# Where the transposed outputs of a sparse attention are read and normalised: per unit on VectorE, or per head after a copy by ScalarE

## The diff under test

ScalarE gets a new function, `take_final`: in slot 0 of a step it copies the transposed outputs and denominators of a unit (4 heads x 9 columns) from PSUM to `FT`, a buffer in SBUF with room for the 8 units of a pair, twice. TensorE waits for this copy (`ft_read`) in the places where it waited for VectorE's product (`o_ready`). VectorE's two operations work on a whole pair at once, in slots 3 and 5 of one step in eight, and after the loop for the last pair.

```diff
--- before.py
+++ after.py
@@ -236,7 +236,8 @@
         dsum = [sb(f"dsum{i}", [P, 4, 64]) for i in range(2)]
         dparts = [sb(f"dparts{i}", [P, 3, 256], BF16) for i in range(4)]
         mh = [sb(f"mh{i}", [P, 2, P], BF16) for i in range(2)]
-        rden = sb("rden", [P, HPI])
+        rden = sb("rden", [P, QT, HPI])
+        FT = [sb(f"FT{i}", [P, QT, HPI, VW]) for i in range(2)]
 
         lg = sb("lg", [P, TILES, EXPERTS])
         r8a = sb("r8a", [P, TILES, EXPERTS])
@@ -296,8 +297,8 @@
             sem("dparts_ready"), sem("dparts_stored"))
         mx_read, mt_ready, mrow_ready = sem("mx_read"), sem("mt_ready"), sem("mrow_ready")
         key_step, bias_step, mx_step = sem("key_step"), sem("bias_step"), sem("mx_step")
-        st_ready, prob_ready, pv_step, ot_ready, ft_ready, fin_step, o_ready = (
-            sem("st_ready"), sem("prob_ready"), sem("pv_step"), sem("ot_ready"), sem("ft_ready"), sem("fin_step"), sem("o_ready"))
+        st_ready, prob_ready, pv_step, ot_ready, ft_ready, ft_read, fin_step, o_ready = (
+            sem("st_ready"), sem("prob_ready"), sem("pv_step"), sem("ot_ready"), sem("ft_ready"), sem("ft_read"), sem("fin_step"), sem("o_ready"))
         res_ready, out_stored = sem("res_ready"), sem("out_stored")
 
 
@@ -896,6 +897,14 @@
                     act.wait_ge(ft_ready, j - 1)
                 act.copy(OT[j % 2][:, :], PS[:, 6, 0:P]).then_inc(ot_ready, 1)
 
+            def take_final(j):
+                pair, qt = UNITS[j]
+                act.wait_ge(ft_ready, j + 1)
+                if pair >= 2:
+                    act.wait_ge(o_ready, pair - 1)
+                act.copy(FT[pair % 2][:, qt, :, :],
+                         PS[:, 7, 128:256].rearrange("p (h c) -> p h c", h=HPI)[:, :, 0:VW]).then_inc(ft_read, 1)
+
             def mrows(j):
                 pair, qt = UNITS[j]
                 act.wait_ge(mt_ready, j + 1)
@@ -905,8 +914,9 @@
                     act.copy(QS[pair % 2][r:r + M_ROWS, :, par, qt * P:(qt + 1) * P], mt[r:r + M_ROWS, :, :]
                              ).then_inc(mrow_ready, 1)
 
-            for j in range(-AHEAD, NU + LAG_PV):
+            for j in range(-AHEAD, NU + LAG_OUT + 1):
                 u, m = j - LAG_PV, j - LAG_MAX
+                u = u if u < NU else -1
                 items = list(enumerate(max_items(UNITS[m][1]))) if 0 <= m < NU else []
                 for r in range(SLOTS8):
                     due = share(items, 6, r)
@@ -922,13 +932,15 @@
                         mrows(j - LAG_ROWS)
                     if r == 1 and j + AHEAD < NU:
                         expk(j + AHEAD)
+                    if r == 0 and 0 <= j - LAG_OUT - 1:
+                        take_final(j - LAG_OUT - 1)
                 if u >= 0:
                     take_output(u)
             act.wait_ge(ot_ready, NU)
             act.wait_ge(mrow_ready, 2 * NU)
             act.wait_ge(prob_ready, KB_BASE[NU])
             act.wait_ge(key_ready, NU)
-            act.wait_ge(ft_ready, NU)
+            act.wait_ge(ft_read, NU)
 
             act.wait_ge(xn_ready, TILES * 4)
             for g in range(GROUPS):
@@ -1205,7 +1217,7 @@
                     pe.wait_ge(mrow_ready, 2 * j)
                 if j >= LAG_ROWS:
 
-                    pe.wait_ge(o_ready, j - 2)
+                    pe.wait_ge(ft_read, j - 2)
                 mt = PS[:, 7, 0:P].bitcast(BF16).rearrange("p (a q) -> p a q", a=2)
                 for a in range(2):
                     ins = pe.transpose(mt[:, a, :], mh[j % 2][:, a, :], ident_b[:, :])
@@ -1244,7 +1256,7 @@
 
                 pe.wait_ge(mrow_ready, 2 * min(j + 3, NU))
                 if j >= 1:
-                    pe.wait_ge(o_ready, j)
+                    pe.wait_ge(ft_read, j)
                 pe.transpose(PS[:, 7, 128:256], OT[j % 2][:, :], ident[:, :]).then_inc(ft_ready, 1)
 
             for j in range(-AHEAD, NU + LAG_OUT):
@@ -1275,7 +1287,7 @@
             pe.wait_ge(ft_ready, NU)
             pe.wait_ge(expk_ready, NU)
             pe.wait_ge(mx_read, MX_BASE[NU])
-            pe.wait_ge(o_ready, NU)
+            pe.wait_ge(ft_read, NU)
 
             for g in range(GROUPS):
                 transposes(3, g)
@@ -1551,18 +1563,17 @@
                                                    ALU.add, ALU.max, mx[j % 2][:, h:h + 1])
                 ins.then_inc(mx_read, 1)
 
-            def outputs(j, part):
-                pair, qt = UNITS[j]
-                ft = PS[:, 7, 128:256].rearrange("p (h c) -> p h c", h=HPI)
+            def outputs(pair, part):
+                s = pair % 2
                 if part == 0:
-                    dve.wait_ge(ft_ready, j + 1)
-                    if j:
-                        dve.wait_ge(o_ready, j)
-                    dve.reciprocal(rden[:, :], ft[:, :, HD]).then_inc(fin_step, 1)
+                    dve.wait_ge(ft_read, QT * (pair + 1))
+                    if pair:
+                        dve.wait_ge(o_ready, pair)
+                    dve.reciprocal(rden[:, :, :], FT[s][:, :, :, HD]).then_inc(fin_step, 1)
                 else:
-                    dve.wait_ge(fin_step, j + 1)
-                    dve.tensor_tensor(OALL[:, pair, qt, :].rearrange("p (h d) -> p h d", h=HPI), ft[:, :, 0:HD],
-                                      rden[:, :].unsqueeze(2).to_broadcast([P, HPI, HD]), ALU.mult).then_inc(o_ready, 1)
+                    dve.wait_ge(fin_step, pair + 1)
+                    dve.tensor_tensor(OALL[:, pair, :, :].rearrange("p t (h d) -> p t h d", h=HPI), FT[s][:, :, :, 0:HD],
+                                      rden[:, :, :].unsqueeze(3).to_broadcast([P, QT, HPI, HD]), ALU.mult).then_inc(o_ready, 1)
 
             for j in range(NU + LAG_OUT + 1):
                 m = j - LAG_MAX
@@ -1570,11 +1581,14 @@
                 for r in range(SLOTS8):
                     if j < NU:
                         top(j, r)
-                    if r in (0, 1) and j >= LAG_OUT + 1:
-                        outputs(j - LAG_OUT - 1, r)
+                    done = j - LAG_OUT - QT - 1
+                    if r in (3, 5) and done >= 0 and done % QT == 0:
+                        outputs(done // QT, (r - 3) // 2)
                     for i, item in share(items, 6, r):
                         row_max(m, i, *item)
-            dve.wait_ge(o_ready, NU)
+            outputs(PAIRS - 1, 0)
+            outputs(PAIRS - 1, 1)
+            dve.wait_ge(o_ready, PAIRS)
 
 
             dve.wait_ge(sg_ready, 2 * TILES)
```

## What the kernel has to compute

```python
_, top_idx = jax.lax.top_k(imp_sel, k_limit)
...
bias = jnp.where(sel, jnp.array(0.0, q.dtype), min_val)
scores = jnp.einsum('bhqd,bhkd->bhqk', q, k) / jnp.sqrt(jnp.array(hd, q.dtype)) + bias
attn = jax.nn.softmax(scores, axis=-1)
o = jnp.einsum('bhqk,bhkd->bhqd', attn, v)
o = jnp.transpose(o, (0, 2, 1, 3)).reshape(B, T, C)
g_o = jax.nn.sigmoid(x @ W_go.T)
return o * g_o @ W_o.T
```

## The kernel as it stood

| | before |
|---|---|
| median of 3 runs | 994.93 us (992.51 to 997.26) |
| the profiled execution, its own time | 996.77 us |
| its span in the trace | 994.9 us |
| busy share of the span: TensorE (PE), VectorE (DVE), ScalarE (ACT), GpSimd (POOL) | 73%, 69%, 46%, 36% |
| mean granted TensorE clock over the span | 0.859 |
| chain that ended last, by engine | DVE 36%, PE 27%, issue 9%, ACT 5%, POOL 4% |
| in it: VectorE top-key operations L1539 and L1537, row maxima L1550 | 14%, 8%, 7% |
| in it: VectorE reciprocal L1561 | 1% |

### Profiler output for the unedited kernel

One profiled execution on the slowest core, in us unless ns is written; L12 is line 12 of the kernel. 1 busy time (PEld: TensorE's weight loads), 2 busy tenths in 40 slices (PEclk: granted clock), 3 DMA queues, 4 the chain that ended last, 5 costly groups with the idle time before them and its releaser, 6 DMA issues.

```text
span 994.9 us, 18455 instructions
## 1 busy us (share of the span) xinstructions
PE 725.2 (73%) x6282; PEld 412.7 (41%) x6361; DVE 684.4 (69%) x1956; ACT 462.2 (46%) x940; POOL 361.1 (36%) x697
## 2 busy tenths in 40 slices
PE   6853599178248888889788898887897896536980
PEld 4742476134014334344343343443443445424750
DVE  3467021156699898998998999989989936761211
ACT  4320021735426666667576576666675672101210
POOL 3004100502554454545444544454455410061005
PEclk9955599578579999999999898999999996557995
DMA  8400200224920012030030020300300000002013
GB/s 265 176 1 27 71 27 20 88 91 132 286 34 2 1 33 38 1 69 2 2 68 2 9 62 1 58 13 2 69 2 1 2 2 1 1 32 73 21 29 84
DMA packets 43575, 47.19 MB, mean 47 GB/s; under 512 B 4525, under 2 KB 35093, under 8 KB 43350
## 3 DMA queue, kind: packets, MB, share of 16 engines
q1 hardware_dynamic: 41430, 41.75, 16.1%
q0 software_dynamic: 2048, 4.20, 1.4%
HBM read 25.78 MB, written 18.84 MB: 45 GB/s over the span
## 4 chain that ended last, share of the span: by engine, by line
DVE 36%; PE 27%; issue 9%; ACT 5%; POOL 4%; DMA 1%; SPq 0%; POOLq 0%; DVEq 0%; ACTq 0%; PEldq 0%
PE PS L945 25%; DVE arena L1539 14%; DVE top L1537 8%; DVE larger L1550 7%; POOL XS L590 2%; POOL XN L596 1%; ACT GAIN L891 1%; PE PS L976 1%; DVE arena L1395 1%; PE PS L1248 1%; DVE XN L1322 1%; ACT arena L833 1%; DVE arena L1487 1%; DVE rden L1561 1%; DVE arena L1485 1%
## 5 line engine op out<-in xcount | busy, mean ns | idle before, releaser
L883 ACT ACTIVATE arena<-PS 128x512 f32<-128x512 f32 x288 | 169.2, 596 | 83.9 <-PE PS L945 80.7
L1537 DVE MAX8 top<-arena 128x8 f32<-128x1024 f32 (+7 forms) x256 | 194.4, 760 | 16.9 <-POOLq L635 8.0
L945 PE MATMUL PS<-arena 128*128 128x256 bf16 (+7 forms) x896 | 187.8, 292 | 9.9 <-issue 5.3
L1539 DVE MATCH_REPLACE8 arena<-top,arena 128x1024 f32<-128x1024 f32 (+7 forms) x256 | 190.1, 743 | 0.1
L1550 DVE CUSTOM_DVE_ANT_0 larger<-PS,GAIN 128x512 bf16<-128x512 f32 (+7 forms) x256 | 109.6, 452 | 34.3 <-PE PS L945 27.2
L891 ACT ACTIVATE GAIN<-PS 128x512 f32<-128x512 f32 (+4 forms) x176 | 91.3, 519 | 57.5 <-PE PS L945 55.4
L945 PE MATMUL PS<-arena,VA 128*9 128x128 f32 x2304 | 111.0, 280 | 5.5 <-ACT arena L883 5.1
L945 PEld LDWEIGHTS PS<-arena 128*128 128x128 bf16 (+1 forms) x896 | 89.2, 114 | 47.6 <-issue 7.2
L945 PE MATMUL PS<-BIAS,ident_b 128*128 128x512 bf16 (+7 forms) x256 | 68.2, 298 | 32.4 <-DVE mx L1550 32.4
L590 POOL DMA_INDIRECT XS<-XN,pos x32 | 35.9, 1123 | 141.4 <-DVE pos L1414 132.9
L596 POOL DMA_INDIRECT XN<-YS,pos x32 | 30.4, 950 | 154.4 <-SPq L484 145.3
(11 more groups left out here) (163 smaller groups left out, 1224.5 us busy)
## 6 DMA issues: line engine op xcount, KB each, us to landing
arena<-stacks SPq DMA_DIRECT2D x32, 192.0 KB
big<-idx_by_pair SPq DMA_DIRECT2D x32, 128.0 KB, 2.8
stacks<-arena SPq DMA_DIRECT2D x8, 384.0 KB, 2.6
XS<-arena SPq DMA_DIRECT2D x1, 2112.0 KB, 18.8
W1s<-in_L_ffn_W_dram SPq DMA_DIRECT2D x1, 2048.0 KB, 9.6
idx_by_pair<-big SPq DMA_DIRECT2D x4, 512.0 KB, 3.1
stacks<-arena SPq DMA_DIRECT2D x8, 256.0 KB, 3.1
arena<-XS SPq DMA_DIRECT2D x14, 128.0 KB, 2.3
```

The lines of the kernel that those rows point to most:

```text
L883: act.activation(PROB[n % 4], PS[:, 4 + n % 2, :], ACT.Exp, scale=HD ** -0.5).then_inc(prob_ready, 1)
L945: return pe.matmul(out_, lhsT, rhs, start=start, stop=stop, skip_group_check=True)
L1537: dve.max(top8[:, :], kv).then_inc(top_step, 1)
L1539: dve.match_replace(kv, top8[:, :], kv, TAKEN).then_inc(top_step, 1)
```

## On the chip

Run time went up by 0.66%.

| | before | after |
|---|---|---|
| median of 10 runs | 994.04 us (991.38 to 997.26) | 1001.42 us (998.05 to 1003.01) |
| ratio to before | | 1.0066, 95% interval 1.0045 to 1.0087 |
| span of the profiled execution | 994.9 us | 999.4 us |
| mean granted TensorE clock over the span | 0.859 | 0.847 |
| from the first to the last `max` of the selection (start to start) | 536.2 us | 545.6 us |

The kernel became 0.66% slower. The selection, which begins with the first unit (at 267.0 us before, so ahead of the 310 us given above for the loop) and ends with the last, takes 9.3 us longer. The stretch from the last `max` to the end is the same (191.7 and 191.7 us). In this pair of executions the part ahead of the first unit took 4.9 us less after the change, which alters no instruction there; so the spans differ by less than the loop.

A forecast was written before the change was run, and what follows sets the result against it. VectorE was taken as the fullest engine of the unit loop, though not a pure limit: 17 us relief plus perhaps 5 us of waits, 22 us, about two thirds counted, 15 us, less 1 us, giving 981 us, range 969 to 992.

The forecast's parts named there:

- Removing a reciprocal of 165 ns and a product of 180 ns per unit relieves VectorE by 22.1 us, 17 us net: Unit loop, VectorE: 64 x 0.345 = 22.1 us removed, 4.8 us added by eight wide pairs, net relief about 17 us.
- The wide pair costs 0.6 us: VectorE, once per eight units: a wide reciprocal and product estimated at 0.6 us, 4.8 us for all eight pairs.
- TensorE's wait for the product, 27.9 us, should nearly go: TensorE's transposes of the row maxima: 27.9 us in 13 waits behind VectorE's product were to nearly go.
- TensorE runs ahead and VectorE's 22.8 us of waits shrink: Row maxima: with TensorE ahead, part of VectorE's 22.8 us of waits for it was to go, perhaps 5 us.
- The slower side: Head of each step: ScalarE's copy delays exponentials and gain copies, 0.27 us in 64 steps, 17 us; 1001 us; chance 0.04.
- Two thirds of 22 us count, less 1 us for the end of the loop: Whole loop: about 15 us of 22 us counted, as TensorE is 85% busy; less 1 us at the end, 14 us.

## Afterwards

### Why the prediction was wrong

It forecast 981 us, 969 to 992, faster; the kernel went from 994.04 to 1001.42 us.
(A unit is a block of 128 queries of one pair of a sequence and an indexer head. A step is the time from one unit's first `max`, the start of its key selection on VectorE, to the next unit's; a pair has eight units and so eight steps. In the third, TensorE does most of the matmuls of 512 columns from which VectorE takes the row maxima of the pair's largest unit. The granted clock is given as a share of full speed: 1.00 is 2.4 GHz, 0.50 is 1.2 GHz.)

**The main cause of the outcome.** The change takes away a wait of 3.35 us in which TensorE was held for VectorE's product once per pair, in the second step. TensorE then runs ahead, is idle for 2.64 us at the start of its work on the largest unit's row maxima, in the last three pairs for another 1.7 to 1.8 us a little later, and does much of that work, which falls into the third step, at half clock: of its 16 matmuls, 12 to 14 in pairs 2 to 5 and 7 in pairs 6 to 8 show 0.61 to 0.63 us in place of 0.38 us, none before, with a granted clock of 0.62 to 0.67 in that step where it was 1.00. VectorE waits for them, and in pairs 2 to 8 the step grows from 8.5 to 9.2 us to 9.6 to 10.1 us. Over all eight pairs the third steps take 7.9 us more, of the 9.3 us by which the loop grew. With the old wait put back into the changed kernel it took 992.28 us, 0.9993 of before. With the waits left as changed, but TensorE's idle time filled with 224 matmuls that nobody needs, it took 991.93 us, 0.9992 of before. Both bring the time back to that of the kernel before, and the second leaves the order of all other work as changed: it fills time in which TensorE would be idle. About 1 us that the first pair lost came back in neither (65.69 us before, 66.58 and 66.71 us in the two, 66.74 us after the change); why is open.

The Trainium skill, in "TensorE: Matmul & The Clock Gate", section "Why this matters for your kernels", advises against long idle gaps on TensorE between bursts of matmuls, because its throughput then drops in mid-kernel. The runs agree: matmuls at half clock followed gaps of 1.7 to 3.35 us, and with the gaps filled the clock was 1.00 throughout pairs 2 to 7. They add that it matters which matmuls follow. The kernel before had the longer single gap (3.35 us) and a second step at a clock of 0.61 or 0.80, and that step took 8.72 us, as it did at a clock of 1.00 in the run with the gaps filled, because VectorE bounds it. What it cost there was less, 0.4 to 0.7 us of the next step in the three pairs with 0.61.

**Step by step.**

- *Removing a reciprocal of 165 ns and a product of 180 ns per unit relieves VectorE by 22.1 us, 17 us net.* This step failed, and with it the forecast gain. The sum of durations was right, but they were not time that VectorE would get back: with the old wait put back, the changed kernel takes 67.02 us for a pair at its best, the kernel before 67.14 us, which makes an estimated 1 us over eight pairs. A selection operation starts 1.00 us after the `max` before it with the reciprocal in between, and 1.00 us after without. With both operations left out of the kernel before, the VectorE-bound steps stayed at 11.25, 8.72, 10.45 and 7.93 us, and the kernel took 995.69 us, no less than the 992.65 us of the kernel before beside it. The profile after the change had a hint: VectorE's busy time over the whole span fell by only 3.3 us (684.4 to 681.1), where the durations say 16.0; overlapping spans are counted once in it. Before the result, the same could be read from the start times in the kernel before: from a `max` to the load of its result is 1.00 us with a reciprocal between them, and 1.00 us in the next round of the same unit, which has none.
- *The wide pair costs 0.6 us.* It is 0.345 + 0.416 = 0.76 us by duration. In the steps it is 0.21 us more in the seventh and 0.12 us less in the eighth (7.41 and 6.38 us, against 7.20 and 6.50 us in the changed kernel's first pair, which has none). The duration was a fair estimate, and it too was not what VectorE paid.
- *TensorE's wait for the product, 27.9 us, should nearly go.* It went, as forecast. That this is a gain was the second failed step: 23.2 us of it came back as waits for row maxima (23.8 to 47.0 us), and 4.7 us as a wait for GpSimd's biases (which stands in the run with the gaps filled as well, and cost nothing there). In the second step TensorE was early: it came to the wait of the seventh pair at 680.39 us, before VectorE began the step at 681.48. A wait in front of an early engine is only moved by taking it away.
- *TensorE runs ahead and VectorE's 22.8 us of waits shrink.* They grew to 30.4 us after the change; with TensorE's gaps filled they were 21.0 us, so they grew through the clock.
- *The slower side was named as ScalarE's copy delaying the exponentials and gains, at 1001 us.* The time is near 1001.42 us, the cause is not: with all 64 copies (194 ns each) and the old wait the kernel takes as long as before. Nor does its sum give 1001 us: 17 us against 17 us is nothing, and no row stood behind the other 6 us, for semaphore waits.
- *Two thirds of 22 us count, less 1 us for the end of the loop.* No row gave the two thirds, and there was nothing to take a share of. The 1 us is not there either: from the last `max` to the end is 191.7 us before and after. The range went down to 969 us, below the 973 us that all 22 us would have given.
- *TensorE's clock* was not in the forecast at all, although the rows showed a wait of over 3 us on an engine whose granted clock was below 1.

The Trainium skill, in "VectorE: DVE Perf Modes", section "Rules for kernel authors", advises for chained VectorE operations to reduce their number. Here 112 operations fewer (1956 to 1844) brought next to nothing; the measurement decides for this kernel, in which each narrow operation stood between two long ones that depend on each other.

What stays open: why in pairs 2 to 5 the matmuls are slow from behind the first wait (2.64 us) on, for about 9 us, and in pairs 6 to 8 only from behind the second (1.72 us), for about 4 us. The first wait is the same in all. The step takes 9.8 to 10.1 us in the former and 9.6 us in the latter. The loss of about 1 us in the first pair is open as well. No run was made on either.

### What to carry to other kernels

Before counting an operation's duration as a gain, look in the timeline at the start times of its neighbours: if the next operation waits for a result of the one before the candidate, the candidate may already be free. A wait of an engine that is early is not a cost, and removing it moves the idle time to another place; ask what the engine does right after that place, and whether another engine waits for it there. If TensorE must idle, let it be ahead of work that nothing waits for, or try to fill the gap with matmuls.

### What was not expected of the hardware

- A reciprocal of 165 ns and a product of 180 ns, put between dependent VectorE operations of 0.9 to 1.2 us, lengthened the steps by nothing (11.25 and 8.72 us with and without them); in the third and seventh steps of a pair, their removal shortened the fastest ones by 0.1 us (8.48 to 8.38, 7.30 to 7.20).
- One wait added to TensorE's queue made a kernel 7 us faster (1.0066 to 0.9993 of the kernel before), and 224 matmuls that nobody needs did as well (0.9992), the latter with the mean granted clock from 300 to 780 us at 1.00 in place of 0.94.
- A semaphore that VectorE raised by itself, with no operation to carry it, came about 1.1 us earlier than one carried by the product at the same place in the program: TensorE's wait was 2.26 us and not 3.35 us. In that run the stretch from the first to the last `max` took 1.5 us more than before.
